# Storing each block's result after the next block's load has been issued, in five stages of a two-layer recurrent network

## What was changed

In stages 2, 3, 5, 6 and 7 SyncE's program is rotated by one step: in turn b it issues the load of block b and then waits for block b-1 and stores it. The last block is stored behind the loop. Loads keep their own wait (the buffer's reader two blocks ago). Buffers, sizes, other engines' programs and all waits on other engines are as they were. Stage 2:

```diff
@@ -563,11 +563,17 @@
                     out=xnb[b % 2].rearrange("p (k c) -> p k c", c=512),
                     in_=xnbf_d.rearrange("(k p) t -> p k t", p=128)[:, :, b * 512:(b + 1) * 512]),
                     f"d{b % 2}", 16, label=f"s2_xnb_{b}")
-                S.wait(sy, f"s2_h1done_{b}")
-                S.inc(sy.dma_start(
-                    out=h1_d.rearrange("(f p) t -> p f t", p=128)[:, :, b * 512:(b + 1) * 512],
-                    in_=h1s.rearrange("p (f c) -> p f c", c=512)),
-                    "o1", 16, label=f"s2_h1st_{b}")
+                if b >= 1:
+                    S.wait(sy, f"s2_h1done_{b - 1}")
+                    S.inc(sy.dma_start(
+                        out=h1_d.rearrange("(f p) t -> p f t", p=128)[:, :, (b - 1) * 512:b * 512],
+                        in_=h1s.rearrange("p (f c) -> p f c", c=512)),
+                        "o1", 16, label=f"s2_h1st_{b - 1}")
+            S.wait(sy, f"s2_h1done_{NBLK - 1}")
+            S.inc(sy.dma_start(
+                out=h1_d.rearrange("(f p) t -> p f t", p=128)[:, :, (NBLK - 1) * 512:NBLK * 512],
+                in_=h1s.rearrange("p (f c) -> p f c", c=512)),
+                "o1", 16, label=f"s2_h1st_{NBLK - 1}")
             sy.wait_ge(S.sem("o1"), 16 * NBLK)
             sy.wait_ge(S.sem("o20"), 16 * 16)
             sy.wait_ge(S.sem("o21"), 16 * 16)
```

Stage 3 (two result buffers, so the index of the buffer moves too):

```diff
@@ -756,11 +762,17 @@
                     out=h1b[b % 2].rearrange("p (f c) -> p f c", c=512),
                     in_=h1_d.rearrange("(f p) t -> p f t", p=128)[:, :, b * 512:(b + 1) * 512]),
                     f"d{b % 2}", 16, label=f"s3_h1in_{b}")
-                S.wait(sy, f"s3_comb_{b}")
-                S.inc(sy.dma_start(
-                    out=x1_d.rearrange("(k p) t -> p k t", p=128)[:, :, b * 512:(b + 1) * 512],
-                    in_=xb[b % 2].rearrange("p (k c) -> p k c", c=512)),
-                    f"o1{b % 2}", 16, label=f"s3_x1st_{b}")
+                if b >= 1:
+                    S.wait(sy, f"s3_comb_{b - 1}")
+                    S.inc(sy.dma_start(
+                        out=x1_d.rearrange("(k p) t -> p k t", p=128)[:, :, (b - 1) * 512:b * 512],
+                        in_=xb[(b - 1) % 2].rearrange("p (k c) -> p k c", c=512)),
+                        f"o1{(b - 1) % 2}", 16, label=f"s3_x1st_{b - 1}")
+            S.wait(sy, f"s3_comb_{NBLK - 1}")
+            S.inc(sy.dma_start(
+                out=x1_d.rearrange("(k p) t -> p k t", p=128)[:, :, (NBLK - 1) * 512:NBLK * 512],
+                in_=xb[(NBLK - 1) % 2].rearrange("p (k c) -> p k c", c=512)),
+                f"o1{(NBLK - 1) % 2}", 16, label=f"s3_x1st_{NBLK - 1}")
             sy.wait_ge(S.sem("o10"), 16 * (NBLK // 2))
             sy.wait_ge(S.sem("o11"), 16 * (NBLK // 2))
 
```

Stages 5 and 6 are changed like stage 2 (`s5_comb` and `s1b`, `s6_hgdone` and `hg`). Stage 7, with four stores a block:

```diff
@@ -1796,12 +1820,21 @@
                     out=hgb[b % 2].rearrange("p (f c) -> p f c", c=512),
                     in_=hg_d.rearrange("(f p) t -> p f t", p=128)[:, :, b * 512:(b + 1) * 512]),
                     f"d{b % 2}", 16, label=f"s7_in_{b}")
-                S.wait(sy, f"s7_otok_{b}")
-                for tt in range(4):
-                    S.inc(sy.dma_start(
-                        out=out_d[(b * 4 + tt) * 128:(b * 4 + tt + 1) * 128, :],
-                        in_=otok[:, tt * 1024:(tt + 1) * 1024]),
-                        "o1", 16, label=(f"s7_st_{b}" if tt == 3 else None))
+                if b >= 1:
+                    S.wait(sy, f"s7_otok_{b - 1}")
+                    for tt in range(4):
+                        S.inc(sy.dma_start(
+                            out=out_d[((b - 1) * 4 + tt) * 128:
+                                      ((b - 1) * 4 + tt + 1) * 128, :],
+                            in_=otok[:, tt * 1024:(tt + 1) * 1024]),
+                            "o1", 16, label=(f"s7_st_{b - 1}" if tt == 3 else None))
+            S.wait(sy, f"s7_otok_{NBLK - 1}")
+            for tt in range(4):
+                S.inc(sy.dma_start(
+                    out=out_d[((NBLK - 1) * 4 + tt) * 128:
+                              ((NBLK - 1) * 4 + tt + 1) * 128, :],
+                    in_=otok[:, tt * 1024:(tt + 1) * 1024]),
+                    "o1", 16, label=(f"s7_st_{NBLK - 1}" if tt == 3 else None))
             sy.wait_ge(S.sem("o1"), 16 * 4 * NBLK)
 
         @block.tensor
```

More of the change, by code:

```diff
@@ L1570, in _ @@
                     f"d{b % 2}", 16, label=f"s5_in_{b}")
-                S.wait(sy, f"s5_comb_{b}")
-                S.inc(sy.dma_start(
-                    out=s1_d.rearrange("(k p) t -> p k t", p=128)[:, :, b * 512:(b + 1) * 512],
-                    in_=s1b.rearrange("p (k c) -> p k c", c=512)),
-                    "o1", 16, label=f"s5_st_{b}")
+                if b >= 1:
+                    S.wait(sy, f"s5_comb_{b - 1}")
+                    S.inc(sy.dma_start(
+                        out=s1_d.rearrange("(k p) t -> p k t", p=128)[:, :, (b - 1) * 512:b * 512],
+                        in_=s1b.rearrange("p (k c) -> p k c", c=512)),
+                        "o1", 16, label=f"s5_st_{b - 1}")
+            S.wait(sy, f"s5_comb_{NBLK - 1}")
+            S.inc(sy.dma_start(
+                out=s1_d.rearrange("(k p) t -> p k t", p=128)[:, :, (NBLK - 1) * 512:NBLK * 512],
+                in_=s1b.rearrange("p (k c) -> p k c", c=512)),
+                "o1", 16, label=f"s5_st_{NBLK - 1}")
             sy.wait_ge(S.sem("o1"), 16 * NBLK)
@@ L1665, in _ @@
                     f"d{b % 2}", 16, label=f"s6_in_{b}")
[L1666 to L1670, removed]
+                if b >= 1:
+                    S.wait(sy, f"s6_hgdone_{b - 1}")
+                    S.inc(sy.dma_start(
+                        out=hg_d.rearrange("(f p) t -> p f t", p=128)[:, :, (b - 1) * 512:b * 512],
+                        in_=hg.rearrange("p (f c) -> p f c", c=512)),
+                        "o1", 16, label=f"s6_st_{b - 1}")
+            S.wait(sy, f"s6_hgdone_{NBLK - 1}")
+            S.inc(sy.dma_start(
+                out=hg_d.rearrange("(f p) t -> p f t", p=128)[:, :, (NBLK - 1) * 512:NBLK * 512],
+                in_=hg.rearrange("p (f c) -> p f c", c=512)),
+                "o1", 16, label=f"s6_st_{NBLK - 1}")
             sy.wait_ge(S.sem("o1"), 16 * NBLK)
```

## The program it belongs to

```python
# layer 0
xn = layernorm(x); s0 = gated_rnn(xn)
h  = gelu(xn @ ternary(W1).T + b1)                 # stage 2, 1024 -> 4096
x1 = x + s0 * silu(h @ ternary(W2).T + b2)         # stage 3, 4096 -> 1024
# layer 1
xn1 = layernorm(x1); y = mamba2_inner(layernorm(xn1))   # stage 4, not touched
s1  = xn1 + y @ W_out + b_out                      # stage 5, 2048 -> 1024
hg  = silu(xn1 @ wg.T / 127) * (xn1 @ wu.T / 127)  # stage 6, 1024 -> 3072
out = x1 + s1 * silu(hg @ wd.T / 127)              # stage 7, 3072 -> 1024
```

## Baseline

| what | value |
|---|---|
| measured times | 6627.4 and 6793.4 us (median 6710.4) |
| profiled execution, its own time | 6634.1 us |
| its span, slowest core (all cores 6586.5 to 6632.5) | 6632.5 us |
| busy: TensorE / VectorE / ScalarE | 59% / 32% / 20% |
| DMA queue of SyncE (q1): MB, share of 16 engines | 335.57 MB, 15.9% |
| DMA queue of GpSimd (q0) | 183.33 MB, 9.8% |
| HBM read and written, over the span | 551 MB, 83 GB/s |
| mean granted TensorE clock, all cores | 0.718 to 0.721 of full speed |

### One profiled run, no edit

The page is one execution under the profiler, slowest core; times in us unless marked ns, Lnnn a source line. Parts: engine busy times, 40 slices in busy tenths (PEclk is TensorE's granted clock), DMA queues, the critical chain, the costliest instruction groups (busy, mean ns, idle before and its releaser), DMA issues. The chain is left out here.

```text
span 6632.5 us, 47991 instructions; the slowest of 8 cores (6586.5 to 6632.5 us)
## 1 busy us (share of the span) xinstructions
PE 3911.8 (59%) x16586; PEld 1774.9 (27%) x16586; DVE 2105.0 (32%) x3626; ACT 1333.8 (20%) x2162; POOL 192.4 (3%) x331
## 2 busy tenths in 40 slices
PE   2121205757555663766876776776553778784666
PEld 1010102323222230422423323323221333331333
DVE  5666666051011112335325335334110111111222
ACT  2424211222100002232232332331000111110000
POOL 0000011010100001000000000000000000001000
PEclk6555557878777885675775765765776889897888
DMA  2121247262444224011010010000435110106332
GB/s 77 46 85 49 84 153 208 64 189 90 152 127 127 86 83 99 1 38 38 1 38 26 13 38 19 20 26 20 120 134 141 50 64 32 64 32 184 114 114 102
DMA packets 295815, 521.96 MB, mean 79 GB/s; under 512 B 12928, under 2 KB 176800, under 8 KB 294560
## 3 DMA queue, kind: packets, MB, share of 16 engines
q1 hardware_dynamic: 243328, 335.57, 15.9%
q0 software_dynamic: 52256, 183.33, 9.8%
HBM read 358.18 MB, written 192.94 MB: 83 GB/s over the span
## 5 line engine op out<-in xcount | busy, mean ns | idle before, releaser
L793 PE MATMUL s_ps_r<-s_h1b,s_wT 128*128 128x512 bf16 x2048 | 461.3, 390 | 320.4 <-DMA s_h1b<-h 320.4
L670 PE MATMUL s_ps_r<-s_xnb,s_wT 128*128 128x512 bf16 x2048 | 466.8, 392 | 256.5 <-DMA s_xnb<-xnbf 213.3
L1704 PE MATMUL s_ps_g<-s_xb,s_wg 128*128 128x512 bf16 x1536 | 376.3, 389 | 234.0 <-DVE s_xb L1679 143.8
L1820 PE MATMUL s_ps_r<-s_hgb,s_wT 128*128 128x512 bf16 x1536 | 347.7, 391 | 223.6 <-DMA s_hgb<-hgT 153.6
L279 PE MATMUL s_ps_tr<-s_idf,s_xtok 128*128 128x128 f32 x256 | 58.9, 405 | 599.1 <-DMA s_xtok<-x 503.4
L1710 PE MATMUL s_ps_u<-s_xb,s_wu 128*128 128x512 bf16 x1536 | 367.4, 382 | 0.0
L1590 PE MATMUL s_ps_r<-s_yb,s_wT 128*128 128x512 bf16 x1024 | 244.4, 405 | 195.1 <-DMA s_xnb<-xn1T 143.4
L793 PEld LDWEIGHTS s_ps_r<-s_h1b,s_wT 128*128 128x128 bf16 x2048 | 204.1, 100 | 577.6 <-issue 348.1
L670 PEld LDWEIGHTS s_ps_r<-s_xnb,s_wT 128*128 128x128 bf16 x2048 | 205.2, 101 | 517.0 <-issue 290.9
L1686 DVE TENSOR_TENSOR s_hg<-s_sg,s_ps_u 128x512 bf16<-128x512 bf16 x192 | 132.1, 688 | 609.6 <-PE s_ps_u L1710 609.6
L775 DVE TENSOR_TENSOR s_gb<-s_s0b,s_gb 128x512 f32<-128x512 f32 x64 | 44.3, 692 | 879.8 <-ACT s_gb L813 879.8
(11 more groups left out here) (275 smaller groups left out, 5380.8 us busy)
## 6 DMA issues: line engine op xcount, KB each, us to landing
s_wf<-W1T POOLq DMA_DIRECT2D x64, 512.0 KB, 5.3
s_wf<-W2T POOLq DMA_DIRECT2D x64, 512.0 KB, 5.9
h<-s_h1s SPq DMA_DIRECT2D x8, 4096.0 KB, 19.7
s_h1b<-h SPq DMA_DIRECT2D x8, 4096.0 KB, 34.9
hgT<-s_hg SPq DMA_DIRECT2D x8, 3072.0 KB, 11.3
s_hgb<-hgT SPq DMA_DIRECT2D x8, 3072.0 KB, 19.6
s_xtok<-x SPq DMA_DIRECT2D x32, 512.0 KB, 9.1
xT<-s_dX SPq DMA_DIRECT2D x64, 256.0 KB, 3.2
```

The lines of the kernel that those rows point to most:

```text
L670: S.inc(t.matmul(ps[:], wT[dc][:, ft * 128:(ft + 1) * 128], xnb[b % 2][:, dc * 512:(dc + 1) * 512], start=(dc == 0), stop=(dc == 7)), "t", ...
L793: S.inc(t.matmul(ps[:], wT[fc][:, do * 128:(do + 1) * 128], h1b[b % 2][:, fc * 512:(fc + 1) * 512], start=(fc == 0), stop=(fc == 31)), "t" ...
L1704: S.inc(t.matmul(ps_g[ft % 3][:], wg[dc][:, ft * 128:(ft + 1) * 128], xb[:, dc * 512:(dc + 1) * 512], start=(dc == 0), stop=(dc == 7)), "t ...
L1820: S.inc(t.matmul(ps[:], wT[fc][:, do * 128:(do + 1) * 128], hgb[b % 2][:, fc * 512:(fc + 1) * 512], start=(fc == 0), stop=(fc == 23)), "t" ...
```

## Timing with the edit

Run time went down by 11.5%.

The changed kernel takes 5884.2 us (median of 11 runs) against 6788.1 us (10 runs of the kernel before): faster, by a ratio of 0.8849 with a 95% interval of 0.8816 to 0.8883. The profiled execution took 5909.8 us (span 5908.2) against 6634.1.

The account below looks back on a forecast made before the run. TensorE was taken to stand still at block borders of five stages, each load issued only behind the previous store. Savings of 254 + 143 + 154 + 120 + 40 + 50 - 25 = 736 from 6634 give about 5900 us, range 5820 to 6060.

Parts of the forecast that it names:

- The border waits in front of the first down projection, the output projection and the last stage: Stages 3, 5 and 7: gaps ended by loads vanish whole, 253.7, 143.4 and 153.6 us.
- The condition: In the touched stages, a load issued one block earlier has a block of 30 us or more to land.
- The gate stage: Stage 6: of 143.8 us, 120 go; the cast and its hand-offs stay, about 3.3 us a border.
- The stage with one output buffer: Stage 2: the 213.3 us of waits mostly change owner, to the output buffer's store; seven borders give 40 us.
- Restarts at the low clock: Matmuls after gaps: fewer restarts give about 50 us; 239 and 225 ns a matmul against 217 unbroken.
- The second load at each stage's start: Start of each stage: a second prefetch competes with the weight loads; 25 us given back, an estimate.
- The strongest rival: Behind stage 2: lower clock for half of 1430 us of matmuls adds about 715, near 6615 us; 0.03 within 2%.

## Review

### Why the prediction was right

The forecast was 5900 us within 5820 to 6060, faster with a chance of 0.96; measured were 5884.2 us. It took 736 us off the profiled time, in seven terms; the two profiled spans differ by 724.3 (6632.5 to 5908.2).

The main cause is what it named: TensorE stood still at the block borders of five stages because the load of the next block was issued only when the block before was finished and its store was on the way. Issued one block earlier, the same loads land while TensorE computes. Idle time at the borders fell from 907.8 to 177.7 us. That it is the lead, and not only the better place in the queue, was shown by putting the load ahead of the store without any lead: that kernel took 6339.0 us and kept 604.8 us of gaps, so of the 730 us that went 303 are had by the order and 427 only with the lead. With the change in the first down projection alone (stage 3) that stage fell from 776.5 to 507.2 us and the others kept their waits (stages 5 and 7 have 143.5 and 155.5 us, before 143.4 and 153.6), so the terms add up as they were added.

Term by term:

- The border waits in front of the first down projection, the output projection and the last stage (stages 3, 5 and 7), whose loads were said to wait for nothing: 253.7, 143.4 and 153.6 us were taken away whole, and all but 1.3 us went. The condition was that a load lands within a block, put at 30 us or more. The tightest case is the output projection, with 27.6 us between its blocks' stores, a load that took a median 25.7, and two borders where TensorE waited 0.5 and 0.8 us: it came in time, but only just.
- The gate stage (stage 6), where a cast stands between the load and TensorE: 120 us forecast, 143.8 to 24.4 is 119.4. Each border keeps 3.5 us for the cast and its hand-offs.
- The stage with one output buffer (stage 2): the wait for the load was to become one for the store of the only buffer, less what TensorE can do meanwhile. 40 us forecast, 60.0 measured (213.3 to 153.3). The mechanism was right, the size was off: 40 us is about seven times the 5.5 us of work in the PSUM banks, as if store and load landed together. At one border of the kernel before, the load that ended the wait landed 21.2 us after the store's issue; at the same border of the changed kernel the store has landed after 17.5, so the new owner of the wait lets go 3.7 us earlier. The timeline of the kernel before:

```profile
1197.36 0.36 SPq L567 DMA_DIRECT2D h<-s_h1s  x1
1197.81 8.65 SPq L562 DMA_DIRECT2D s_xnb<-xnbf  x1
...
1218.58 1.86 PE L670 MATMUL s_ps_r<-s_xnb,s_wT 128*128 128x512 bf16 x4 [22.08 <-DMA s_xnb<-xnbf]
```

and of the changed kernel at the same border:

```profile
1184.64 0.36 SPq L568 DMA_DIRECT2D h<-s_h1s  x1
1185.09 7.94 SPq L562 DMA_DIRECT2D s_xnb<-xnbf  x1
1202.11 2.13 ACT L690 ACTIVATE s_h1s<-s_ps_r,s_b1s 128x512 bf16<-128x512 f32 x3 [17.54 <-DMA h<-s_h1s]
...
1202.94 1.44 PE L676 MATMUL s_ps_r<-s_xnb,s_wT 128*128 128x512 bf16 x3 [13.97 <-ACT s_h1s L690]
```

TensorE there ran on for the three PSUM banks (24 matmuls, 5.4 us) and then stood 13.97 us until ScalarE had its buffer back. A second such buffer took nearly all of the rest: 2.9 us of these waits were left and the kernel took 5716.4 us.

- Restarts at the low clock: 50 us forecast, because TensorE restarts at the lower clock after a gap. After one of 20.4 us in stage 6 of the kernel before, its first eight matmuls take 3.37 us at a granted clock of 0.50, which is 1.2 GHz; eight take 1.73 at the full clock. Matmul busy time in stages 3, 5, 6 and 7 fell by 17.6, 20.1, 5.0 and, on a core whose clock held to the end, 13.5 us: 56 together. In stage 3 a matmul costs 217 ns in place of 225.
- The second load at each stage's start, which was said to compete with the weights: 25 us given back, an estimate. The first waits of stages 3, 5, 6 and 7 grew from 66.7 to 71.2, 51.7 to 57.8, 90.2 to 103.9 and 70.0 to 73.7 us, 28.0 together. The kernel with the load ahead of the store and no lead loads one block at a stage's start, and there the four waits sum to 262.9 to 277.6 us over the eight cores, as before (264.5 to 281.4); with two loads they are 283.3 to 306.6. So the growth comes with the change's earlier second load. That it is competition for the engines of the transfers is argued and not shown.

The agreement of 736 with 724.3 is closer than the terms are, and in part luck. As measured above they come to 758 us: stage 2 gave 20 more than forecast, the restarts 6 more. The lower clock of two cores at the end of the profiled execution took 25 of it back (stage 7's matmuls took 359.1 us there, 334.2 on another core), which no term foresaw. The remaining 9 are small: 3.9 of new waits in stages 5 and 6, and 4.8 that the stages that were not touched took longer.

The strongest rival, a granted clock that falls to its lower level (1.2 GHz) when the gaps go, did not come: stage 3 ran 444 us without a gap at 1.00, which is 2.4 GHz, and on all eight cores its unbroken stretch of matmuls took 443.5 to 444.7 us.

The rule of the Trainium skill that fits is in "DMA: Bandwidth & Descriptors", section "Rules for kernel authors": issue the DMA early, compute, and wait late. The trace agrees: stage 3's load became slower, 40.4 us for 34.9, and the stage 270 us shorter, since the load's flight now lies under the matmuls of a block.

One thing the forecast passed over: the single output buffer that still costs stage 2 153 us costs stage 6, which has one too, 2.6 us in all. Timeline at a border of stage 6 in the changed kernel:

```profile
4774.23 2.29 DVE L1703 TENSOR_SCALAR s_xb<-s_xf 128x4096 bf16<-128x4096 f32 x1
4774.27 0.36 SPq L1686 DMA_DIRECT2D hgT<-s_hg  x1
...
4776.88 3.06 PE L1728 MATMUL s_ps_g<-s_xb,s_wg 128*128 128x512 bf16 x8 [3.49 <-DVE s_xb L1703]
...
4788.76 2.24 DVE L1710 TENSOR_TENSOR s_hg<-s_sg,s_ps_u 128x512 bf16<-128x512 bf16 x3 [12.24 <-PE s_ps_u L1734]
...
4789.59 1.89 PE L1728 MATMUL s_ps_g<-s_xb,s_wg 128*128 128x512 bf16 x8 [0.51 <-DVE s_hg L1710]
```

The store of `hg` holds VectorE until 4788.76, 14.5 us after its issue. (The profile names TensorE there, but the matmuls that VectorE needs had ended at 4782.2; the stores of `hg` land 10.5 to 14.3 us after their issue.) TensorE meanwhile fills three pairs of PSUM banks, 48 matmuls, and waits only 0.51 us. In stage 2 three banks are 24 matmuls and the store is a third larger. So in these two stages one buffer is enough where the work in the banks bridges the store's flight.

### What to carry to other kernels

Two buffers for a load bring no overlap while the queue that fills them waits, in program order, for the block being computed: look for loads that are issued right behind a store, and move the wait for the result behind the next load. Putting the load ahead of the store gave 295 us here and with a block of lead besides 724, so the lead is the part to secure. After that the next wait, in one stage here, was for the store of a single output buffer; compare its flight with the work that the PSUM banks can take up, and add a buffer only where they can't.

### What the runs showed of the hardware

The same load can take twice as long, by what flies with it: in the kernel that issues it ahead of the store, without a lead, part 6 of the page (KB each, median us to landing) reads

```profile
s_h1b<-h SPq DMA_DIRECT2D x8, 4096.0 KB, 15.8
```

so stage 3's load of 4096 KB took 15.8 us, against 34.9 in the kernel before. There it stands behind the block's store of 2048 KB, and 4096 KB of GpSimd's loads, which that store releases, fly beside it. How much each of the two costs was not separated.

Cores of one die need not share a clock. Windows of the kernel with stage 3 alone changed, the same 100 us of core 4 (first row) and core 6 (second row), both inside their unbroken stage 3 (length, then PE, PEld, DVE, ACT and POOL busy, each with its count, then PEclk, DMA share, GB/s; PEld is one weight load a matmul; on core 6 some records of PE are missing):

```profile
1850.00:1950.00 100.00, 100.00 (x465) 45.36 (x464) 20.53 (x30) 9.62 (x14) 3.52 (x4) 1.00 0.57 174
...
1850.00:1950.00 100.00, 99.32 (x378) 41.55 (x384) 16.61 (x24) 8.24 (x12) 1.76 (x2) 0.82 0.33 105
```

Core 4 is granted 1.00 and loads weights 464 times; core 6 on the same die is granted 0.82 and does it 384 times. Core 7 had 0.82 as well and core 5 1.00; on the other die it was cores 2 and 3 that had 0.81, and cores 0 and 1 had 1.00. In the changed kernel's profile cores 0 and 1 had 0.80 and 0.81 from 5785 to 5831 us, while cores 2 and 3 had 0.93 and 0.96. So it goes by pairs in these windows. Stage 3 took 443.5 us of matmuls on core 4 and 531.7 on core 6 (41 of its 2048 records are missing). What sets it was not tried. The Trainium skill, in "TensorE: Matmul & The Clock Gate", Part 1, states that a current limiter takes a whole die to 13/16 of the clock once three of its cores run dense matmuls. In these windows the rows differ: a level near that occurs, but on two cores of a die while the other two have 1.00 in the same stage, and in the changed kernel all eight cores ran the 2048 matmuls of stage 3 in 443.5 to 444.7 us, which is the full clock. Whether a whole die falls together at other times these windows don't show.
